# Reordering the seam between the last attention head and the token tiles in a fused attention and experts kernel

### What is the reference?

```python
# layer 0: attention with one head of 32 (all tokens against all tokens), per sample
x  = x + softmax((xf@Wt+bt) @ (xf@Wp+bp).T) @ (xf@Wg+bg) @ W_out0 + b_out0
# layer 1: Nystrom attention, 8 heads of 32, 128 landmarks (means of 8 tokens)
q, k, v = split(layernorm(t) @ w_qkv.T); q = q * 32**-0.5
q_l, k_l = landmark_means(q), landmark_means(k)
kernel_1 = softmax(q @ k_l.T)      # 1024 x 128 per head
kernel_2 = softmax(q_l @ k_l.T)    # 128 x 128 per head
kernel_3 = softmax(q_l @ k.T)      # 128 x 1024 per head
pinv = kernel_2.T / (n1 * ninf); six times: pinv = pinv @ (2*I - kernel_2 @ pinv)
t = t + heads_joined(kernel_1 @ (pinv @ (kernel_3 @ v))) @ w_out1.T + b_out1
# layer 2: 16 experts, the best 2 of each token
xn = layernorm(t); probs = softmax(xn @ W_gate); top2 = top_k(probs, 2)
t = t + sum over top2 of prob * (gelu(xn @ W1[e]) @ W2[e])
```

### Which lines change?

On TensorE the first turn and the scores of the third tile come directly behind the last head; `queries(2)` and `head_values` follow them, and `queries(3)` and the first turn of the inverse sums move into the next step. The wait for the last evacuated queries moves ahead of the scores of the fifth tile, the first that read them. ScalarE no longer evacuates the last two query blocks. VectorE does, with a new `query_rows`, and its own order of inverse sums, maxima and head values in the first two steps changes to match.

```diff
@@ TensorE @@
                 finish(2 * NT - 1)
-                queries(2)
-                head_values(range(HEADS)).then_inc(y_head_mm, 1)
                 for s in range(NT + 2):
                     if s < NT:
                         for k in range(2):
                             turn_probs(2 * NT + s, k)
+                    if s == 2:
+                        pe.wait_ge(q_ready, i * 4 + 4)
                     for k in range(2):
                         if s + 2 < NT:
                             scores(2 * NT + s + 2, k)
                     if s == 0:
+                        queries(2)
+                        head_values(range(HEADS)).then_inc(y_head_mm, 1)
+                    if s == 1:
+                        pe.wait_ge(y_head_ready, i + 1)
+                        turn_inverses(0)
                         queries(3)
-                        pe.wait_ge(y_head_ready, i + 1)
-                    if s == 1:
-                        pe.wait_ge(q_ready, i * 4 + 4)
...
-                    if s < NT:
+                    if 1 <= s < NT:
                         turn_inverses(s)
@@ ScalarE @@
                     if s + 1 < NT:
                         exponentials(2 * NT + s + 1)
-                    if s == 0:
-                        query_rows(2)
                     turned(2 * NT + s)
-                    if s == 0:
-                        query_rows(3)
@@ VectorE @@
+                def query_rows(k):
+
+                    dve.wait_ge(q_mm, i * 4 + k + 1)
+                    dve.tensor_scalar(qT[:, k % NG, (k // NG) * 512:(k // NG) * 512 + 512], PS[:, Q_BANK[k], :], HD ** -0.5, None,
+                                      ALU.mult).then_inc(q_ready, 1)
...
                     if s == 0:
+                        inverses(0)
+                        maxima(2 * NT + 2)
+                        query_rows(2)
                         dve.wait_ge(y_head_mm, i + 1)
                         dve.tensor_tensor(Y_sb, PS[:, 0, 0:D].rearrange("p (h d) -> p h d", d=HD),
                                           scale_c.unsqueeze(2).broadcast_to([P, HEADS, HD]), ALU.mult).then_inc(y_head_ready, 1)
-                        inverses(0)
...
-                    if s + 2 < NT:
+                    if 1 <= s and s + 2 < NT:
                         maxima(2 * NT + s + 2)
+                    if s == 1:
+                        inverses_turned(0)
+                        query_rows(3)
...
-                    if s < NT:
+                    if 1 <= s < NT:
                         inverses_turned(s)
```

### Where does the old version spend its time?

One profiled execution on the slowest core, in us unless ns is written; L12 is line 12 of the kernel. 1 busy time (PEld: TensorE's weight loads), 2 busy tenths in 40 slices (PEclk: granted clock), 3 DMA queues, 4 the chain that ended last, 5 costly groups with the idle time before them and its releaser, 6 DMA issues.

```text
span 932.1 us, 21048 instructions
## 1 busy us (share of the span) xinstructions
PE 876.8 (94%) x6733; PEld 682.5 (73%) x6734; DVE 535.2 (57%) x1553; ACT 446.6 (48%) x1013; POOL 366.7 (39%) x457
## 2 busy tenths in 40 slices
PE   7999989999999999999999998889999999999994
PEld 5566767565767666676756676678999999999983
DVE  4677748687756688674878785654652222222221
ACT  3624377633349553347672435935444444444430
POOL 3340003161223143222313222355776666676764
PEclk9999999999999999999999999989999999999998
DMA  4100000300000210000142005296544443333330
GB/s 125 47 1 1 1 2 35 103 1 1 1 1 2 83 54 1 2 1 2 35 148 91 2 1 173 73 337 153 74 79 68 70 66 63 57 66 59 59 55 3
DMA packets 49771, 51.23 MB, mean 55 GB/s; under 512 B 12832, under 2 KB 42912, under 8 KB 49696
## 3 DMA queue, kind: packets, MB, share of 16 engines
q0 software_dynamic: 16768, 19.01, 12.8%
q1 hardware_dynamic: 30608, 31.11, 10.4%
q10 hardware_dynamic: 2320, 0.14, 0.2%
HBM read 33.13 MB, written 19.06 MB: 56 GB/s over the span
## 4 chain that ended last, share of the span: by engine, by line
PE 72%; DVE 11%; issue 5%; DMA 5%; ACT 3%; POOL 2%; SPq 1%; ACTq 0%; POOLq 0%; DVEq 0%
PE PS L729 12%; PE PS L1212 12%; PE PS L1223 11%; PE PS L1112 8%; PE PS L766 6%; DVE neg_max L1480 3%; PE PS L845 3%; PE PS L917 3%; PE PS L839 3%; PE PS L938 3%; PE PS L834 3%; DMA out_dram<-low,row_of 2%; PE PS L1037 1%; DMA low<-rows_scratch,token_of 1%; PE PS L922 1%
## 5 line engine op out<-in xcount | busy, mean ns | idle before, releaser
L1480 DVE TENSOR_REDUCE neg_max<-PS 128x1 f32<-128x1024 f32 (+1 forms) x96 | 117.4, 1223 | 76.2 <-PE PS L845 34.3
L1212 PE MATMUL PS<-low 128*128 128x128 f32 x1264 | 155.4, 277 | 0.0
L2103 DVE TENSOR_SCALAR low<-PS,slot_gate 128x256 f32<-128x256 f32 x79 | 38.2, 484 | 196.2 <-PE PS L1223 121.8
L1223 PE MATMUL PS<-arena,low 128*128 x632 | 149.3, 379 | 0.0
L1212 PEld LDWEIGHTS PS<-low 128*128 128x128 f32 x1264 | 149.0, 193 | 0.2
L729 PE MATMUL PS<-ident,arena 128*128 128x128 f32 x1008 | 132.4, 275 | 11.5 <-ACT arena L1340 9.1
L729 PEld LDWEIGHTS PS<-ident,arena 128*128 128x128 f32 x1008 | 114.5, 143 | 32.9 <-issue 23.6
L1340 ACT COPY arena<-PS 128x1024 f32<-128x1024 f32 x96 | 98.4, 1025 | 82.8 <-PE PS L729 82.8
L1223 PEld LDWEIGHTS PS<-arena,low 128*128 128x128 f32 x632 | 114.1, 190 | 12.3
L1418 ACT ACTIVATE low<-PS 128x512 f32<-128x512 f32 x79 | 47.2, 597 | 155.8 <-PE PS L1212 155.7
L1327 ACT ACTIVATE arena<-PS,neg_max 128x1024 f32<-128x1024 f32 x64 | 71.4, 1115 | 71.8 <-DVE neg_max L1480 70.4
(11 more groups left out here) (280 smaller groups left out, 1371.6 us busy)
## 6 DMA issues: line engine op xcount, KB each, us to landing
arena<-in_L_ffn_W_dram SPq DMA_DIRECT2D x32, 512.0 KB, 6.8
out_dram<-t SPq DMA_DIRECT2D x4, 1024.0 KB, 9.2
arena<-in_x_dram SPq DMA_DIRECT2D x3, 1024.0 KB, 6.5
rows_scratch<-arena SPq DMA_DIRECT2D x4, 512.0 KB, 3.3
rows_scratch<-arena SPq DMA_DIRECT2D x8, 256.0 KB, 2.6
low<-rows_scratch,token_of POOLq DMA_INDIRECT x79, 2.9
out_dram<-low,row_of POOLq DMA_INDIRECT x79, 3.8
arena<-in_x_dram SPq DMA_DIRECT2D x2, 512.0 KB, 5.0
```

Of the source, the lines that this page charges most:

```text
L1212: mm = pe.matmul(PS[:, 2 + p, hc * P:(hc + 1) * P], w1_now[:, p, c * H + hc * P:c * H + (hc + 1) * P], xgT[:, p, c, :], start=c == 0, stop ...
L1223: mm = pe.matmul(PS[:, 6 + p, 0:D], hT[:, p, c, :], w2_sb[:, bass.ds(e * (HC * D) + c * D, D)], start=c == 0, stop=c == HC - 1)
L1480: dve.tensor_reduce(dst, src, AX.X, ALU.max, negate=True).then_inc(s_max, 1)
```

### How long did it take before?

| what | before |
|---|---|
| median of three runs | 935.43 us (933.68 to 936.04) |
| profiled execution, its time | 933.86 us |
| its span | 932.1 us |
| PE (TensorE) busy | 876.8 us, 94% |
| DVE (VectorE) busy | 535.2 us, 57% |
| ACT (ScalarE) busy | 446.6 us, 48% |
| share of PE in the chain that ended last | 72% |
| mean granted TensorE clock | 0.991 of full speed |

### What did the forecast say?

TensorE was taken to bound the kernel at the seam; 0.64 + 1.38 = 2.02 us per pass, 8.1 us in four, gave 927.3 to 929.4 us, allowing for the fourth pass. Forecast 927.8 us, range 925.8 to 931.5 us.

### Faster or slower?

Faster: a run takes 0.7% less time than it did.

The changed kernel took 927.3 us (median of four runs, 925.65 to 930.18) against 934.55 us of the kernel before (933.01 to 936.04, four runs). The ratio is 0.993, with a 95% interval of 0.9917 to 0.9943: faster by about 7 us. The profiled run is the slowest of the four, 930.18 us with a span of 928.4 us, so its trace shows the smallest gain.

The account below looks back on a forecast made before the run.

Parts of the forecast that it names:

- The sum at the seam: TensorE's gaps ahead of the first query projection and the third tile's turn close: 0.64 + 1.38 = 2.02 us each pass.
- The start of the exponentials: On ScalarE, the third tile's exponentials start about 5 us sooner, so TensorE reaches the third turn with its input ready.
- ScalarE's further lead: Behind the seam TensorE sets the tiles' pace of 3.78 us, so ScalarE being further ahead is worth nothing.
- ScalarE being freed of the projections: At the seam ScalarE no longer waits for projections; VectorE takes over two evacuations, adding 1.4 us in idle time.
- The prediction's way to the other side: VectorE's fixed order pushes maxima back, gaps stay, 1.4 us added each pass: 941.0 us; chance 0.04 for slower by over 0.3%.
- how the fourth pass could lose its share: If other transfers set the landing of the 7.39 us gather ahead of the experts, the fourth pass keeps 2 us to itself.

### Why was the prediction right, and where a step of it missed?

**The main cause.** The gain comes from TensorE's order at the seam. With the first turn and the third tile's scores ahead of the query projection, TensorE no longer stands 0.64 us for the last step of the inverse, nor 1.38 us for the third tile's exponentials and copies. From the last head's product in the first pass to that in the fourth, 447.75 us became 441.22: 2.18 us in each of the three passes between. The fourth pass gave its gain back to a wait for GpSimd that had cost next to nothing before. With this order alone, and the evacuation still on ScalarE, the kernel took 927.32 us, the time of the whole change (927.3 us, against 934.55 before).

**The sum at the seam.** The prediction took 0.64 + 1.38 = 2.02 us from each pass, and 2.18 us were measured. Two traces of the same three passes differ by up to 0.5 us (441.22 us with the change and 441.63 in a kernel that differs from it in the fourth pass alone; 447.75 and 448.23 likewise before), so the 2.18 stands for 2.0 to 2.3. The seam by itself shows it better: from the last head's product to the fourth tile's turn it took 16.77 us before and 14.48 after, in the first pass and in the fourth alike, 2.29 us less. Marked idle time is here a little less than what closing a gap brought, because in these traces instructions that wait for nothing start before their predecessors end. From the start of the last head's product to the next instruction it was 0.94 us before and 0.14 after, a difference of 0.80 for a marked gap of 0.64; ahead of the third turn it was 1.81 and 0.27, a difference of 1.54 for 1.38.

**The start of the exponentials.** Those of the third tile were to start about 5 us sooner. They began 9.05 us behind the last head's product before (579.61 - 570.56) and 3.59 us after (567.22 - 563.63), 5.46 us sooner. That ScalarE's further lead would be worth nothing held too: its idle time ahead of all tiles' exponentials grew from 6.2 to 23.5 us, and the tiles still follow every 3.75 us (574.36 to 578.11).

**What VectorE's evacuation is worth.** The prediction counted on ScalarE being freed of the projections. This was not needed. With VectorE evacuating in the old order, the kernel took 933.64 us (934.79 before), 0.72 us less in each of the first three passes; the 0.64 us gap stayed, and ScalarE's copy for the fourth tile ended only just ahead of its turn. With the new order and ScalarE evacuating, no gap came back: ScalarE began the third tile's exponentials 4.72 us behind the last head's product (568.38 - 563.66), against 9.05 before, and its 0.60 us evacuations fit into its idle time. The prediction's way to the other side, VectorE's two evacuations pushing the maxima back, for 941.0 us, did not come about: they took 0.69 us each, and in the fourth pass VectorE stood 0.96 to 1.45 us ahead of the maxima of the third to the sixth tile, waiting for TensorE's scores.

**The step that missed: how the fourth pass could lose its share.** The prediction allowed that the fourth pass might keep its 2 us to itself, because the gather ahead of the experts (7.39 us) might land when other transfers let it. The fourth pass did lose its share, and more, but by another mechanism. The gather took 7.24 us and moved along: with GpSimd's late wait removed from both kernels (its last two writes issued early, among the heads), the turn of gathered rows that waits for it came 8.66 us sooner (605.17 against 613.83), which is the gain of all four passes. What held the pass was GpSimd, which waits for its last write of the routed tokens' places between the inverse sums of the third and the fourth tile (the reciprocals by which the products are scaled). Before, these sums came just in time (turned at 589.96 with no gap). With the change TensorE asks for the sums 2.3 us sooner, counted from the last head's product (17.09 us behind it with the early writes, where nothing holds them, and 19.40 before). How large the gap is depends on the run besides: GpSimd went on 19.15 us behind the last head's product (582.78 - 563.63), 17.80 before (588.36 - 570.56), and 16.71 with the order alone (580.37 - 563.66), where the gap was 1.15. The head values, which release the loads of expert weights, come 1.27 us later with the new order (5.93 us behind the last head's product, 4.66 before), but GpSimd went on 13.1 us behind those loads before, 13.2 with the change and 10.8 with the order alone, so a share of theirs in the gap is not shown.

**What was luck.** The forecast of 927.8 us was met within 0.5 us because two misses came together, a seam worth a little more than the sum and a loss of another origin in the fourth pass. With the wait removed by the early writes the changed kernel took 924.24 us, below the whole range of 925.8 to 931.5 us, and it stays below it if the 0.7 to 1.0 us that the same edit gave in the kernel before is added.

**What that gap cost.** In the profiled run TensorE lost 3.59 us standing and 2.8 us in a stretch at the lower clock behind it: from the start of the product ahead of the gap to the turn of the gathered routing cells a tile later it took 10.14 us (580.14 to 590.28), against 3.75 us with the early writes (580.65 to 584.40). A lead of 6.93 us at the last head of the fourth pass (570.56 before, 563.63 after) should have grown to 9.2 behind the seam; at the first long wait for gathered expert rows it was 3.0 (turn at 613.94 before, 610.94 after), so in this run the fourth pass gave back 6.2 us, its own share and that of nearly two others. With the last two writes issued early, among the heads, the kernel took 924.24 us, ratio 0.9881; the same edit in the kernel before gave 0.9989 (0.9977 to 1.0001). The early writes are thus worth 3.1 us by the medians or 4.6 by the ratios in the changed kernel, and 0.7 or 1.0 in the kernel before: the cost that the change brought on is some 2.4 to 3.6 us. Its size differs by run: TensorE stood 3.59 us in the profiled run of the change, which is also the slowest of its four, and 1.15 us in that of the order alone.

**What is argued only.** That the weight loads make the last write slow was not tried by itself; moving the writes ahead of the loads changes their issue and the traffic beside them at once. Another indirect transfer of GpSimd, the gather of the routing cells, speaks for it: in the changed kernel with early writes, issued at 576.85 under a DMA share of 1.07 (576 to 580 us), it landed after 6.5 us, and in the changed kernel itself, issued at 582.78 when the share was about to fall from 0.90 to 0.20, after 3.4 us. Why the last write took 11.15 us with the change and 8.71 with the order alone, issued 1.3 us behind the loads in both, stays open. The Trainium skill, page "DMA: Bandwidth & Descriptors", section "Issuing engines are not separate DMA queues", says that transfers started from SyncE, ScalarE and GpSimd run on the same 16 DMA engines and interleave. The trace fits this: with loads from SyncE in flight the DMA share was 0.85 to 1.12 from 564 to 580 us, and the write that GpSimd issued at 570.84 took 11.15 us.

### What carries over to other kernels?

Where an engine with a fixed order stands at a seam, put the work whose inputs are ready, and which starts the longest chain on other engines, ahead of the work that only has to be done sometime; here that order was the whole gain, and moving an evacuation to an idler engine gave nothing measurable on top. When a stage gets shorter, look for waits that just fitted before, on engines that were never on the chain: ask when their input lands, and what releases the transfers beside it. A periodic gain should be checked in each period, since the last of four passes here gave its share back, and more.

### What was not expected of the hardware?

After TensorE had stood 3.59 us, its granted clock fell to half, the 1.2 GHz level of its two, for several microseconds, though work was ready again. The windows of the changed kernel (busy time of TensorE, its weight loads, VectorE, ScalarE and GpSimd, then the granted clock, DMA share, GB/s):

```profile
580.00:584.00 4.00, 0.78 (x18) 0.38 (x16) 1.31 (x2) 4.00 (x20) 1.22 (x2) 0.91 0.90 273
584.00:588.00 4.00, 3.62 (x13) 3.16 (x14) 1.95 (x6) 0.41 (x3) 1.63 (x6) 0.50 0.20 61
588.00:592.00 4.00, 3.63 (x31) 1.99 (x29) 1.56 (x5) 1.35 (x3) 0.09 (x1) 0.74 0.00 0
```

At that level the output projection of a tile took 1.91 us instead of 1.03, and a tile's eight turns 1.92 instead of 1.04. So that wait of 3.59 us cost 6.4 us. The waits of 1.15 us (the order alone) and 1.67 us (the evacuation alone, in the old order) at the same place were not followed by such a fall: a tile's turns behind them took 1.04 us. The kernel before has the fall too, at another place: behind its wait of 3.18 us for gathered expert rows the granted clock was 0.53 from 612 to 616 us, and an output projection took 1.91 us. In the five other kernels this wait is 2.96 to 3.27 us, and the 4 us from its end show a granted clock of 0.50 to 0.65.

GpSimd's rows show 0.98 us for a write that landed 11.15 us after its start. The Trainium skill, page "Perfetto Trace Analysis", section "Per-instruction lifecycle: what the profiler-reported window actually captures", says that the profiled window of such a DMA ends with the making of its descriptors and leaves out the movement of the data; this trace agrees, with 0.98 us in the row and 11.15 us on the chain.
